# Attention: real-part output tiles ahead of the scores, scores in one run

### What is the reference?

```
ar  = einsum('bhnd,bhmd->bhnm', qr, kr) + einsum('bhnd,bhmd->bhnm', qi, ki)
ai  = einsum('bhnd,bhmd->bhnm', qi, kr) - einsum('bhnd,bhmd->bhnm', qr, ki)
mag = sqrt(ar ** 2 + ai ** 2 + 1e-08) * HD ** (-0.5)
w   = softmax(mag, axis=-1)
out_r = einsum('bhnm,bhmd->bhnd', w, vr)...reshape(Bsz, N, D)
out_i = einsum('bhnm,bhmd->bhnd', w, vi)...reshape(Bsz, N, D)
attn_r = out_r @ Wo_r.T + bo_r
attn_i = out_i @ Wo_i.T + bo_i
```

### What was edited?

All 16 real-part products now stand ahead of the scores, in the same order; the 256 score matmuls follow without a break, then the 16 imaginary products and the values, as before. No other engine's program changes, and the waits stay with their instructions.

```diff
-            def scores(c, between):
+            def scores(c):
...
-                            if g % 2 and (i, k, g) != (3, 1, 3):
-                                between(4 * i + 2 * k + g // 2)
                     mm.then_inc(pair_done, 1)
-                between(15)
...
             def first(c):
-                scores(c, lambda i: None)
+                scores(c)
                 values(c)
                 pe.wait_ge(w_lo_done, 2)
...
-                BETWEEN = (4, 7, 10, 13)
-                for at in range(8):
-                    output(c - 1, 0, at // 4, at % 4)
-
-                def between(i):
-                    if i in BETWEEN:
-                        for at in range(8 + 2 * BETWEEN.index(i), 10 + 2 * BETWEEN.index(i)):
-                            output(c - 1, 0, at // 4, at % 4)
-
-                scores(c, between)
+                outputs(c - 1, 0)
+                scores(c)
                 outputs(c - 1, 1)
                 values(c)
```

### What did one profiled run look like?

The page is one execution under the profiler, slowest core; times in us unless marked ns, Lnnn a source line. Parts: engine busy times, 40 slices in busy tenths (PEclk is TensorE's granted clock), DMA queues, the critical chain, the costliest instruction groups (busy, mean ns, idle before and its releaser), DMA issues. The chain is left out here.

```text
span 2880.4 us, 36220 instructions
## 1 busy us (share of the span) xinstructions
PE 2679.6 (93%) x13688; PEld 2192.8 (76%) x13688; DVE 1709.9 (59%) x2235; ACT 1169.0 (41%) x1697; POOL 255.2 (9%) x245
## 2 busy tenths in 40 slices
PE   7999899999999899979999999489997989989788
PEld 6888778888888688867888888378885877767666
DVE  5478765854487766734222222377763899998254
ACT  3334464224333553213111111056655666654354
POOL 1130202102220213000000000000004000000000
PEclk9999999999999999999999999799998999999899
DMA  8884749886974769735333333689955111132431
GB/s 293 203 229 174 182 136 249 265 280 175 225 220 152 168 182 249 232 114 209 130 147 131 121 126 131 168 198 240 239 149 176 51 51 58 51 128 92 165 110 36
DMA packets 198014, 477.96 MB, mean 166 GB/s; under 512 B 20050, under 2 KB 86610, under 8 KB 184852
## 3 DMA queue, kind: packets, MB, share of 16 engines
q1 hardware_dynamic: 169280, 358.75, 38.2%
q0 software_dynamic: 22576, 77.94, 14.4%
q10 hardware_dynamic: 6052, 39.85, 3.4%
HBM read 354.85 MB, written 90.18 MB: 155 GB/s over the span
## 5 line engine op out<-in xcount | busy, mean ns | idle before, releaser
L51 PE MATMUL enc_acc<-enc_b_hi,enc_w_hi 128*128 128x512 f32 x1792 | 702.8, 392 | 39.1 <-DVE enc_block L592 23.2
L52 PE MATMUL enc_acc<-enc_b_lo,enc_w_hi 128*128 128x512 f32 x1792 | 700.0, 391 | 0.0
L53 PE MATMUL enc_acc<-enc_b_hi,enc_w_lo 128*128 128x512 f32 x1792 | 699.6, 390 | 0.0
L574 DVE TENSOR_TENSOR enc_w_lo<-enc_w_raw,enc_w_hi 128x1024 fp32r<-128x1024 f32 x224 | 300.6, 1342 | 393.1 <-ACT enc_w_hi L454 393.0
L454 ACT ACTIVATE enc_w_hi<-enc_w_raw 128x1024 fp32r<-128x1024 f32 x224 | 236.7, 1058 | 603.3 <-PE enc_acc L53 486.8
L51 PEld LDWEIGHTS enc_acc<-enc_b_hi,enc_w_hi 128*128 128x128 f32 x1792 | 338.2, 189 | 113.1 <-issue 37.7
L52 PEld LDWEIGHTS enc_acc<-enc_b_lo,enc_w_hi 128*128 128x128 f32 x1792 | 338.3, 189 | 70.7 <-issue 1.0
L53 PEld LDWEIGHTS enc_acc<-enc_b_hi,enc_w_lo 128*128 128x128 f32 x1792 | 338.2, 189 | 70.5
L51 PE MATMUL proj_acc<-proj_s_hi,proj_w_hi 128*128 128x512 f32 x512 | 200.4, 391 | 20.2 <-DVE proj_s_lo L826 20.2
L849 DVE TENSOR_SCALAR proj_stage_d<-proj_acc,proj_b_col 128x512 f32<-128x512 f32 x64 | 43.6, 743 | 289.1 <-PE proj_acc L53 289.1
L52 PE MATMUL proj_acc<-proj_s_lo,proj_w_hi 128*128 128x512 f32 x512 | 200.1, 391 | 0.0
(11 more groups left out here) (194 smaller groups left out, 4460.1 us busy)
## 6 DMA issues: line engine op xcount, KB each, us to landing
enc_w_raw<-in_w_enc SPq DMA_DIRECT2D x296, 512.0 KB, 4.6
enc_w_raw<-in_w_enc POOLq DMA_DIRECT2D x88, 512.0 KB, 7.8
qkv<-proj_stage_d SPq DMA_DIRECT2D x32, 1024.0 KB, 3.9
enc_block<-enc_block POOLq DMA_DIRECT2D x60, 512.0 KB, 12.2
proj_s_raw<-s SPq DMA_DIRECT2D x18, 1024.0 KB, 8.0
sup_a_lo<-attn SPq DMA_DIRECT2D x66, 256.0 KB, 3.1
s<-enc_block SPq DMA_DIRECT2D x64, 256.0 KB, 4.5
qkv<-proj_stage_a ACTq DMA_DIRECT2D x16, 1024.0 KB, 3.9
```

Source lines behind the costliest of these rows:

```text
L51: nc.tensor.matmul(out, ah, bh, start=first, stop=False)
L52: nc.tensor.matmul(out, ah, bl, start=False, stop=False)
L53: return nc.tensor.matmul(out, al, bh, start=False, stop=last)
L574: nc.vector.tensor_tensor(w_lo[:, n % WS], in_slot(raw_index(g, p, i)), w_hi[:, n % WS].bitcast(F32), ALU.subtract).then_inc(w_lo_done, 1)
```

### How long did it take before?

| what | value |
|---|---|
| time, median of 3 (lowest, highest) | 2880.1 us (2879.66, 2888.27) |
| profiled execution, its own time | 2882.18 us |
| profiled execution, span | 2880.4 us |
| PE busy over the span | 2679.6 us (93%) |
| L1164 score matmuls, L1182 value matmuls | x2048, x512 |
| L1003, ScalarE `o_hi`, mean of one | 592 ns |
| L1027, ScalarE negated `kk`, mean of one | 1056 ns |
| L1111, VectorE `o_lo`, mean of one | 688 ns |

### What did the forecast say?

Two attention loops near 35.06 us, TensorE's work and the Q and K load, were taken to bound it; 0.27 + 26.0 + 3.0 + 0.1 + 2.75 + 4.4 = 36.5 us a chunk, 10 to 13 us more overall: 2891.5 us, range 2883 to 2899.

### What happened to the run time?

Run time went up by 0.59%.

| | time |
|---|---|
| before, median | 2879.88 us (2877.53 to 2888.27, 4 executions) |
| after, median | 2897.72 us (2895.14 to 2900.98, 4 executions) |
| ratio | 1.0059, interval 1.0046 to 1.0073 |
| after, profiled execution: its time, span | 2895.14 us, 2893.3 us |

The change makes the kernel 17.8 us slower.

The account below looks back on a forecast made before the run.

Parts of the forecast that it names:

- The stall: Attention, TensorE: after 12 of 16 real products it stands from about 1969.4 to 1971.75 us, awaiting the last `o_lo`.
- The loop through the load: Attention: the last score releases the next Q and K load, carrying the delay round; 36.5 us a chunk, 1.5 us more.
- The way to the other side: Attention loads: later transfers meet less traffic, land some 2 us sooner after issue, the wait vanishes; 2875 us; chance of faster 0.12.
- The saved returns between products and scores: TensorE in attention: three returns between the matmul kinds removed, roughly 0.2 us each; about 0.8 us a chunk in the faster case.
- The step that failed: TensorE after the wait: four products take 2.75 us, priced from 48 product matmuls in 11.01 us.
- the load's and the scores' terms: Attention chunk sum: second half of K lands 26.0 us after the load's issue; 256 scores enter at 4.4 us.
- Chunks outside the steady five: Attention's second and third chunks: somewhat more delay, as the landing is later; included in 10 to 13 us over seven chunks.

### Why was the prediction right in direction and low in size?

The forecast was 2891.5 us, 11.4 us above the median of before, in a range of 2883 to 2899; measured were 2897.7 us, 17.8 us more than before. The main cause of the outcome is that TensorE now meets the product tile k = 3 of the real part before it has any scores to do, stands idle there for the last `o_lo` piece, and starts the next load of Q and K later for it. The stage runs through eight chunks of work; in the last six of them that wait was 1.6 to 4.1 us each in the two traces of the change, 13.4 us in sum in the first trace, where the kernel before had none. When the four products of k = 3 alone were put behind the scores, with the scores still in one run, the kernel took 2877.4 us. When TensorE's order was kept and ScalarE and VectorE built their `kk` halves after all `o` pieces, it took 2881.3 us. The kernel before took 2880.3 us next to them. Either edit alone takes the loss away. The periods below run from the first Q load of one chunk to that of the next, and five in a row were summed, from the first that begins after 1900 us.

- **The stall.** The prediction said that TensorE would stand from about 1969.4 to 1971.75 us in the chunk it looked at, some 2.3 us. The trace after has 2.49 us in that chunk. This step held.
- **The loop through the load.** It said that the delay is carried round, since the next load waits for the last score: 36.5 us a chunk. The chunks at full clock took 35.8 to 36.7 us, against 35.0 before. The loop is there: with the even half of Q and K loaded 128 scores earlier the time fell from 2897.7 to 2886.6 us. Its terms were a little off: in a chunk of 35.85 us K landed 25.5 us after the issue of the load (26.0 in the forecast), and the 256 scores took 3.9 us (4.4 in the forecast). And the landing was taken as the only thing that sets the wait; with it out of the way 1.3 us of stall was left in each chunk, the length of ScalarE's and VectorE's own chain.
- **The way to the other side.** The forecast allowed that loads issued later might land some 2 us sooner after their issue, so that the wait vanishes. That did not happen: behind the first of the five periods K landed 25.5 to 26.7 us after the issue, against 25.8 to 26.9 us before.
- **The saved returns between products and scores.** It counted three returns from products to scores, at 0.2 us each, 0.6 us in all, and named about 0.8 us where it priced the other side. The runs of scores go from five to one, so it is four returns, and with the stall gone the chunks took 33.8 us (k = 3 behind the scores) or 33.65 us (`kk` halves last) against 35.0 us: 1.2 to 1.4 us. This term was too small. TensorE thus reached k = 3 earlier, and with it the wait grew.
- **The step that failed: all matmuls of the sum were priced at the full clock.** Four products were put at 2.75 us. In three of five periods of one trace, and in two of the other, they took 4.2 to 4.5 us behind the stall, at a granted clock of 0.62 to 0.67; at the full clock they took 2.9 us. With eight extra matmuls in the stall the clock stayed at 1.00 and the kernel took 2892.9 us, 4.8 us less, though the intervals of the two times overlap. Five periods took 11.5 us more than before (mean of two traces). The longer products at the low clock make up 4.5 us of this in one trace and 2.7 us in the other. What is left is wait less saved returns, 1.5 to 1.7 us a chunk, close to the 1.5 us forecast, though by a larger saving than was written down. The closeness is in part luck: the load's and the scores' terms were too large, and the first of the five periods, where the load lands late, made up for it.
- **Chunks outside the steady five.** The prediction allowed somewhat more in the second and third. The first of the five periods took 39.0 and 39.7 us (35.2 and 35.1 before), where the load lands later (27.2 and 28.0 us after its issue), the stall was 3.3 and 4.1 us and the clock was low behind it. The four products of the chunk ahead of it took 5.3 and 4.5 us, the clock being low there too. More was lost here, as forecast, and more than was allowed for.
- **Open.** Attention began 2.2 to 3.1 us later in both traces of the change than in both of before (1836.0 and 1836.6 against 1833.5 and 1833.8 us), in code that the change doesn't touch; the four other kernels began at 1833.1 to 1835.5 us. No run separates that from the scatter of executions, so some 3 us of the 17.8 us (17.8 less the stage's mean of 14.9) stay unexplained. The stage's own 14.9 us is the mean of 11.5 and 18.4 us, as the first chunks of the two traces of before differ by 6 us.

The Trainium skill, "TensorE: Matmul & The Clock Gate", section "HAM oscillation — how this bites in real kernels", describes a matmul loop whose wait for a DMA lets TensorE's clock fall, so that the next tile starts at half rate, tile after tile. The traces agree in kind, with one difference: here the stall is followed by the low clock in some chunks and not in others. Stalls of 2.07 and 2.82 us were followed by it, stalls of 2.14 and 2.48 us were not. Whether it strikes can't be read off the stall's length in these rows.

### What carries over to other kernels?

Work spread between other work may look like needless switching and yet be what covers a wait: before gathering it, ask what each piece waits for on the slowest engine, and leave the piece with the latest input (here k = 3) behind the rest. Where the next load is released by the end of a run of work, a delay put ahead of that run is paid in the next chunk again. And a stall on TensorE should be priced with the products behind it at half clock as a possibility, not with its own length alone.

### What was not expected of the hardware?

- Behind some stalls of 2.1 to 4.1 us the products started 0.427 us apart for most of the four tiles, against 0.227 us at full clock, and it came in two or three of five periods of one and the same program. The Trainium skill, "TensorE: Matmul & The Clock Gate", section "Wait — 56ns, not 53.3ns?", gives 426.7 ns and 215.7 ns for 512 columns at the two clocks. The first agrees with these rows; the second is 11 ns below what they show, and for this kernel the rows decide.
- Doing more matmuls did not make the kernel slower and probably made it faster: with 8 more in each of seven chunks it took 4.8 us less, with overlapping intervals, and the clock behind the stall stayed at 1.00.
- The small score matmuls ran at full pace in one run of 256 in the loop (3.96 us), but in the last chunk, whose code is run once, gaps for which the profile shows no wait opened among them: 4.22 and 4.52 us in the two kernels without a stall, against 1.2 to 2.6 us in the others, which reach that point later or with breaks. The loop's first pass had such gaps too (0.4 to 3.7 us), its later passes none. The traces point to the fetching of instructions: in each of the eight, the DMA queue q8, which the profile calls "instruction", moved a packet inside the gap of the last chunk or up to some 2 us ahead of it, and only one or two between 1912 and 2095 us. No run changed that alone, so it stays a likely cause and not a shown one.
